# Five-stage decoder: first inputs of the attention stages loaded and normed one stage earlier, first stacks ahead of values, split gate products

## The diff under test

Tiles, weights and rows of mx are allocated ahead of linear attention and loaded during it, those of a1 during the state space stage, those of a2 during a1's MLP. The first norm of a1 (its moments and root) runs at the end of the state space stage, the moments of a2 and the whole first context of a2 (load, norm, turn) during a1's MLP. In each attention stage the first two stacks come ahead of the rest of the set-up (masks, all key slots but one) and of the first values (and, in mx, the first context). a1's first affine is shared by DVE and POOL. In a2 both halves of a block's value products now follow one another. The last stage's gate weights are loaded and split during a2's MLP, and its gate products become three split products each. MLP buffers for parked x and for xh go from two to one.

```diff
 def attention_steps(...):
         for group in before:
             yield from side(group)
+        for _ in range(2):
+            yield from stack()
+            yield from split(True)
+        yield "rest",
+        for group in during:
+            yield from side(group)
         yield "steady",
...
                 sums = [("values", *blocks[at - 2 + part], 1 - part)] if at > 1 - part else []
-                if job.summed and part == 0:
+                if job.pairs:
+                    sums = [("values", *blocks[at - 1], i) for i in range(2)] if part and at else []
+                elif job.summed and part == 0:
                     yield from sums
...
 def softmax_attention(...):
-        for i, tile in enumerate(kst):
+        def slot_made(i):
...
+        slot_made(0)
...
+        def rest_made():
+            if causal: ...        # neg_a, neg_b: the same memsets and affine_selects as before
+            if upper: ...         # kept: the same
+            for i in range(1, k_slots):
+                slot_made(i)
...
+            if part == "rest":
+                rest_made()
...
 def mixed_attention(self, scope):
-        W = {n: self.weight(scope, "weights_landed", f"L0_xattn_{n}", [P, KC, C]) for n in ("Wq", "Wk", "Wv", "Wcq")}
...
+        W, wp, row, ctx = self.mixed     # loaded by load_mixed(), called in linear_attention
...
-            jobs, q_slots, k_slots, tiled, [[("context", 0, i)] for i in range(VG + 1)] + [[("own", 0, i)] for i in range(KC + TB)],
+            jobs, q_slots, k_slots, tiled, [[("own", 0, i)] for i in range(KC)],
+            [[("own", 0, i)] for i in range(KC, KC + TB)] + [[("context", 0, i)] for i in range(VG + 1)], beside, ...
...
 def state_space(...):
+        self.load_inputs("a1")
...
+        for b in range(NB):
+            self.nc.sync.wait_ge(*has("normed", "ss", b))
+            self.nc.sync.dma_start(self.parked[0][...], self.batch(self.X, b)).then_inc(*self.lands(f"x_parked{b}"))
+        v.wait_ge(*has("normed", "ss", 0))
+        self.moments(lambda t: self.X[:, t, :], TB, "first", 0)
+        self.rsqrt(TB, "first", 0)
...
 def block_attention(...):
-            before = whole([(0, ("context", 0, "load", u)) for u in range(2)] + own_of(0, 0, 0, 0, 0)
-                           + [step for u in range(len(groups)) for step in context_of(0, u, 0, 0, 0)]
-                           + values_of(0, 0, *range(4)))
+            before, during = whole(own_of(0, 0, 0, 0, 0)), whole(values_of(0, 0, *range(4)))
...
-            before = whole(first_of(0, 0, 0) + own_of(0, 0, 0, 0, 0) + [step for h in range(NG) for step in values_of(0, h, 0)])
+            before = whole(first_of(0, 0, 0) + own_of(0, 0, 0, 0, 0))
+            during = whole([step for h in range(NG) for step in values_of(0, h, 0)])
...
 def mlp(...):
+        if not last:
+            self.load_inputs("a2")
+            for u in range(2):
+                self.context_load(0, u)
...
+        if last:
+            parts[6] += [("gates", 0), ("gates", 1)]
+            parts[10] += [("gates_split", 0)]
+            parts[12] += [("gates_split", 1)]
+        else:
+            for u in range(2):
+                for at, kind in ((6, "stats"), (8, "norm"), (10, "turn")):
+                    parts[at + u] += [("context " + kind, u)]
...
 def scaled_ffn(...):
-        w1 = self.weight(scope, "w1_landed", "w1_w", [P, KC, FF])
-        w2 = self.weight(scope, "w2_landed", "w2_w", [P, KC, FF])
+        w1, w2 = self.gate_parts
...
-                    self.product(bank[:, :], [(w[:, k, fs], xt[:, k, :]) for k in range(KC)]).then_inc(...)
+                    self.split_product(bank[:, :], [((w[0][:, k, fs], w[1][:, k, fs]), (xh[:, k, :], xl[:, k, :])) for k in range(KC)]
+                                       ).then_inc(...)
```

More of the change, by code:

```diff
@@ L164, in sb, with fence @@
         return scope.enter_context(self.nc.sbuf_tensor(name, shape, dt))
-    def fence(self, *kept):
+    def fence(self, *kept, running=()):
         nc = self.nc
-        flags = [*self.flags.values(), *(b.freed for b in self.banks + self.twins)]
+        flags = [*(f for name, f in self.flags.items() if name not in running), *(b.freed for b in self.banks + self.twins)]
         for eng in (nc.tensor, nc.scalar, nc.vector, nc.gpsimd, nc.sync):
@@ L647, in attention_steps @@
         for block, part in ((-2, 1), (-1, 0), (-1, 1)):
-            yield "values", *blocks[block], part
+            if block == -1 or not jobs[0].pairs:
+                yield "values", *blocks[block], part
         for group in waiting:
@@ new lines, in load_inputs, with groups_of @@
+    def load_inputs(self, tag):
+        sp, inputs = self.nc.sync, self.inputs[tag]
+        for n, tile in inputs.row.items():
+            sp.dma_start(tile, self.a[n].rearrange("(o c) -> o c", o=1).to_broadcast([P, C])).then_inc(*self.lands("inputs_landed", tag))
+        for n, tile in (("wq", inputs.wq), ("wk", inputs.wk), ("wv", inputs.wv), ("li1_w", inputs.wo)):
+            sp.dma_start(tile[:, :, :], self.a[f"{tag}_{n}"]).then_inc(*self.lands("inputs_landed", tag))
+    def groups_of(self, nkb):
+        return [(i0, min(4, nkb - i0)) for i0 in range(0, nkb, 4)]
@@ new lines, in context_root, with context_dve @@
+    def context_root(self, b, u):
+        _, j0, n, kp = self.context_group(u)
+        self.rsqrt(n, "context", b, u, np_=kp)
+    def context_dve(self, b, u, part):
+        v, (tile, j0, n, kp) = self.nc.vector, self.context_group(u)
+        if part == "stats":
+            v.wait_ge(*self.has(f"ct_landed{u % 2}", b, u))
+            self.moments(lambda j: tile[0:kp, j, :], n, "context", b, u, np_=kp)
+        elif part == "norm":
+            self.normalize(lambda j: tile[0:kp, j, :], lambda j: tile[0:kp, j, :], n, "context", b, u, np_=kp)
@@ new lines, in context_turn, with context_turned @@
+    def context_turn(self, ring, b, u):
+        pe, (tile, j0, n, kp) = self.nc.tensor, self.context_group(u)
+        bank = self.take(ring, "context", b, u)
+        pe.wait_ge(*self.empty("context", b, u))
+        pe.wait_ge(*self.has("normed", "context", b, u))
+        for j in range(n):
+            m = pe.transpose(bank[:, P * j:P * j + kp], tile[0:kp, j, :], self.ident[0:kp, 0:kp])
+        m.then_inc(*self.fills("context", b, u))
+    def context_turned(self, b, u):
+        v, (_, j0, n, kp) = self.nc.vector, self.context_group(u)
+        yt, w = self.inputs["a2"].yn[b % 2], P * (n - 1) + kp
+        v.wait_ge(*self.full("context", b, u))
+        v.tensor_scalar(yt[:, 0, P * j0:P * j0 + w], self.bank("context", b, u)[:, 0:w], self.col("a2_lny_g"), self.col("a2_lny_b"),
+                        ALU.mult, ALU.add).then_inc(*self.frees("context", b, u))
+        if u == len(self.groups_of(CB)) - 1:
+            v.wait_ge(*self.freed("context", b, u))
+            v.tensor_copy(yt[:, 0, CTX:CTXE], yt[:, 0, CTX - 1:CTX]).then_inc(*self.up("context_made", b))
@@ L1501, in block_attention @@
         xh = xb if cross else sb("xh", [P, TB, C])
[L1502 to L1507, removed]
+        groups = self.groups_of(nkb)
         last_job = lambda b: NG * b + NG - 1
@@ L1522, in job @@
                 y_after=lambda: [self.full("residual", tag, b - len(ys), TB - 1)] if b >= len(ys) else [],
-                needs={("own", b, "turn", KC - 1), *([("context", b, "end", len(groups) - 1)] if cross else [])})
+                needs={("own", b, "turn", KC - 1), *([("context", b, "end", len(groups) - 1)] if cross and b else [])})
         jobs = [job(b, h) for b in range(NB) for h in range(NG)]
@@ L1576, in pe_part @@
             elif part == "context" and i == "turn":
[L1577 to L1584, removed]
+                self.context_turn(self.spare, b, u)
             elif part == "value":
@@ L1649, in dve_part @@
                 m.then_inc(*self.frees("own", b, u))
[L1650 to L1670, removed]
+            elif part == "context" and i == "turn":
+                if u == 0 and b >= 2:
+                    v.wait_ge(*self.full("value", b - 2, NG - 1, len(groups) - 1))
+                    v.wait_ge(*self.full("k", last_job(b - 2), len(KEY_CUTS) - 1))
+                self.context_turned(b, u)
+            elif part == "context" and i != "end":
+                self.context_dve(b, u, i)
             elif part == "finish" and i != "residual":
@@ L1684, in pool_part @@
                 g.wait_ge(*has("normed", "first", b))
-                for t in range(TB):
+                for t in range(TB if b else TB // 2):
                     g.tensor_tensor(x[:, t, :], x[:, t, :], row["L1_xattn_ln1_g"], ALU.mult).then_inc(*up("scaled", b))
@@ L1738, in attention_blocks @@
             if not cross:
-                self.fence()
+                nc.vector.wait_ge(*self.has("affine_made", 0))
+                self.moments(lambda t: self.X[:, t, :], TB, "a2", 0)
+                self.rsqrt(TB, "a2", 0)
```

(82 more changed lines are left out.)

183 lines of the change are left out of this document (107 added, 76 removed).

## What the kernel has to compute

```
x = layernorm(x + linear_attention(x))
x = layernorm(x + mixed_attention(x, ctx))      # causal self attention + attention over ctx, 16 heads of 16
x = layernorm(x + experts_ffn(x))
x = layernorm(x + state_space(x))
x = layernorm(x + two_blocks(x, ctx))           # a1: masked self attention + MLP, a2: attention over ctx + MLP,
                                                # 16 heads of 32, norms ahead of x and ctx in each
h = silu(x @ w1.T * s1) * (x @ w2.T * s2)       # 256 -> 1024
h = gelu(h @ h1.T * ..);  h = gelu(h @ h2.T * ..)   # 1024 -> 1024
x = layernorm(x + h @ w3.T * ..)                # 1024 -> 256
```

## The kernel as it stood

| | |
|---|---|
| median of 3 runs | 4295.47 us (4291.03 to 4319.25) |
| the profiled execution | 4302.12 us, its span 4300.9 us |
| busy | PE 85%, DVE 53%, PEld 50%, ACT 38%, POOL 23% |
| mean granted TensorE clock | 0.887 |

### Its profile

One profiled execution on the slowest core, in us unless ns is written; L12 is line 12 of the kernel. 1 busy time (PEld: TensorE's weight loads), 2 busy tenths in 40 slices (PEclk: granted clock), 3 DMA queues, 4 the chain that ended last, 5 costly groups with the idle time before them and its releaser, 6 DMA issues. The chain is left out here.

```text
span 4300.9 us, 58733 instructions
## 1 busy us (share of the span) xinstructions
PE 3672.1 (85%) x22060; PEld 2143.0 (50%) x22060; DVE 2263.7 (53%) x4083; ACT 1655.6 (38%) x3025; POOL 969.1 (23%) x1022
## 2 busy tenths in 40 slices
PE   6679999999997974688877488999999996799998
PEld 4433444444433752345546344555555544576767
DVE  6647667566672345444435356666676534434332
ACT  1125546546464211233334124545545454222222
POOL 1100000000001011233233314554545453200000
PEclk9857989979997986789988769999999998899999
DMA  1111211212110401434421152433434311121211
GB/s 35 33 44 44 61 36 45 52 40 63 35 47 22 151 6 48 66 59 62 64 44 50 47 70 44 63 57 55 66 51 64 56 24 63 55 74 54 64 59 59
DMA packets 144194, 229.41 MB, mean 53 GB/s; under 512 B 40868, under 2 KB 90792, under 8 KB 140840
## 3 DMA queue, kind: packets, MB, share of 16 engines
q1 hardware_dynamic: 143912, 225.65, 25.2%
HBM read 99.39 MB, written 8.91 MB: 25 GB/s over the span
## 5 line engine op out<-in xcount | busy, mean ns | idle before, releaser
L897 DVE TENSOR_REDUCE a_mp<-bank 128x1 f32<-128x384 f32 (+2 forms) x1280 | 704.4, 591 | 485.7 <-PE bank L755 478.1
L863 ACT ACTIVATE a_p<-bank 128x512 f32<-128x512 f32 (+1 forms) x1088 | 594.3, 596 | 686.1 <-PE bank L780 667.9
L863 ACT ACTIVATE mx_p<-bank 128x512 f32<-128x512 f32 (+3 forms) x1088 | 548.9, 557 | 500.0 <-PE bank L780 279.2
L897 DVE TENSOR_REDUCE mx_mp<-bank 128x2 f32<-128x768 f32 (+4 forms) x640 | 597.8, 956 | 271.2 <-PE bank L755 163.9
L933 POOL TENSOR_TENSOR a_pair<-a_p 128x512 f32<-128x512 f32 x384 | 489.0, 1304 | 513.3 <-ACT a_p L863 513.3
L755 PE MATMUL bank<-a_ks,a_qs 96*128 96x384 f32 (+2 forms) x1280 | 449.3, 422 | 77.4 <-issue 56.2
L780 PE MATMUL bank<-a_qs,a_ks 98*128 98x512 f32 (+1 forms) x1088 | 427.7, 460 | 40.0 <-DMA a_qs<-a_mt 24.9
L755 PEld LDWEIGHTS bank<-a_ks,a_qs 96*128 96x128 f32 x1280 | 258.0, 203 | 234.1 <-issue 137.4
L201 POOL TENSOR_TENSOR rs<-ve,neghalf 128x4 f32<-128x4 f32 (+2 forms) x80 | 77.4, 968 | 1304.9 <-DVE ve L196 1261.5
L780 PE MATMUL bank<-mx_qs,mx_ks 50*128 50x512 f32 (+3 forms) x1088 | 351.9, 505 | 20.6 <-DMA mx_qs<-mx_mt 13.0
L755 PE MATMUL bank<-mx_ks,mx_qs 48*128 48x384 f32 (+4 forms) x1280 | 324.7, 448 | 11.8 <-issue 7.4
(11 more groups left out here) (293 smaller groups left out, 5557.0 us busy)
## 6 DMA issues: line engine op xcount, KB each, us to landing
sf_raw<-in_h_w SPq DMA_DIRECT2D x64, 512.0 KB, 3.5
a_ks<-a_kh SPq DMA_DIRECT2D x96, 192.0 KB, 4.5
ex_w<-in_L_ffn_w SPq DMA_DIRECT2D x16, 1024.0 KB, 5.0
a_qs<-a_qh SPq DMA_DIRECT2D x64, 256.0 KB, 5.9
mx_ks<-mx_kh SPq DMA_DIRECT2D x192, 48.0 KB, 2.1
a_ks<-a_kl SPq DMA_DIRECT2D x48, 192.0 KB, 5.2
mx_qs<-mx_qh SPq DMA_DIRECT2D x128, 64.0 KB, 2.2
mx_rec<-mx_flat SPq DMA_DIRECT2D x128, 64.0 KB, 2.0
```

Source lines behind the costliest of these rows:

```text
L863: act.activation(probs[place % len(probs)][0:kp, q0:T], self.bank(part, n, kb, h)[0:kp, q0:T], ACT.Exp, scale=scale).then_inc(*self.frees( ...
L897: v.tensor_reduce(best[:, tiled * j:tiled * j + tiled, i, ci], bank[:, 0:w] if tiled == 1 else bank[:, :, 0:w], AX.X, ALU.max).then_inc(*s ...
```

## Timing with the edit

Change in run time: -2.9%.

The changed kernel takes 4179.17 us (median of 4 runs, 4166.07 to 4184.35), the one before 4297.54 (4 runs). The ratio is 0.9707, with a 95% interval of 0.9686 to 0.9729: 118 us less. The profiled execution is the shortest of the four, with a span of 4164.8 us against 4300.9, so the two profiles lie 136 us apart. It had a mean granted clock of 0.892; the other three runs had 0.884 to 0.888 and took 13 to 18 us more.

What follows compares the result with a forecast made beforehand. TensorE was taken to bound the kernel inside the stages, idling behind serial chains at stage starts. Terms 25 + 30 + 30 - 5 + 12 + 22 = 114 us off gave 4181 us, range 4145 to 4225.

Steps and rivals of the forecast that it cites:

- Main cause: Starts of attention stages and last stage: serial chains idle TensorE on the end's path; time removed comes off nearly whole.
- a2's start: Start of a2: 44 us from first turn to first maxima shrinks by about 23, the chain ahead by 7: 30 us.
- a1's start: Start of a1: some 20 of 39.2 us idle before the first turn go, 10 more by values during stack travel: 30.
- mx's start: Start of mx: of 32 us of idleness and context products before the turn, 5 to 8 stay: about 25 us gained.
- Last stage: Last stage: the 14.3 us wait for loads mostly goes, 12 gained; split gate products gain 27 on paper, 22 after added splits.
- Work moved into a1's MLP: a1's MLP: a2's context work reappears there, where DVE and ACT have room; 5 us allowed as cost.
- The new order of a2's values: Steady part of a2: steady parts keep their work, and the new order of values was priced at nothing.
- The strongest way to the slower side: a2: grouped values delay scores feeding ScalarE about 0.8 us in each of 208 blocks, 166 us, ending at 4350; slower: 0.02.

## Looking back

### Why the prediction held in sum, and where its terms failed

The measured time is 4179.17 us, 118 us under the 4297.54 of before; forecast were 4181 us and 114 us off. The sum held because its misses cancelled, and because the median run gained less than the profiled one, whose terms are judged here.

**Main cause.** TensorE (PE) used to stand behind serial chains at the starts of four stages: mx, a1, a2 and the last. Taking loads, norms and memsets out of these chains shortened them by 79.7 of the profiles' 136 us, in the steps from the stage ahead to the first turned maxima (the transposed row maxima that end a job's first pass) or to the first gate product. The rest is a2's new order of value products, 37.7 us, and the split gate products, 21.4, less 3 in other steps. Putting only a2's first context back lengthened a2's start by 21.6 us and gave back 2.6 ahead of it. Putting the old order of first stacks, values and masks back at all three attention starts cost 21.8 us in these steps, and the whole kernel took 4199.8 us, 21 more. That these chains lie on the path that sets the end, and that the work moved into the stage ahead costs next to nothing there (a1's MLP with the whole first context in it: 99.8 us, without it 99.3), was argued and is shown by these steps; the whole kernel with a2's context put back took 4189.5 us, 10 more, with an interval that overlaps.

**a1's start, 30 us forecast.** 23.4 measured: 13.4 before the first turn (transpose of the normed x), where 20 were expected, and 10.0 of the 10 us of values hidden in the stack's journey. The first norm, half an affine on two engines and the second norm are still a chain: PE idles 25.9 us ahead of the turn.

**a2's start, 30 us forecast.** 31.9 measured: 9.7 in the chain ahead of the first turn and 22.2 behind it, against 7 and 23.

**mx's start, 25 us forecast.** 11.7 measured (10.6 to 16.7 over all kernels with the changed start); this term was mis-sized. Two things were overlooked. The 23.3 us of idleness ahead of mx's first product include the end of linear attention: its last output is normed only at 175.0 us in the changed kernel, 5 us after its last product, and DVE and GpSimd then clear tiles until the turn at 177.5. And what was put behind the first stacks did not fit into their journey, a wait of 7.4 us in the kernel before: six memsets of 0.91 us on DVE hold up the values, 7.25 us of context products follow, and the first maxima come 31.6 us after the turn though they wait for nothing else. DVE in the changed kernel (start, duration):

```profile
191.68 0.75 DVE L910 SCALAR_TENSOR_TENSOR mx_kl<-bank,cols,mx_kh 128x512 fp32r<-128x512 f32 x1 [4.66 <-ACT mx_kh L870]
192.70 0.91 DVE L689 MEMSET mx_ks<- 32x1024 f32 x1 [0.27 <-issue]
...
198.61 0.91 DVE L689 MEMSET mx_ks<- 32x1024 f32 x1 [0.27 <-DVE mx_ks L689]
199.56 1.09 DVE L1171 TENSOR_TENSOR mx_vs<-bank,mx_rows 128x256 f32<-128x256 f32 x3
```

With the old order mx's first turned maxima came 5.5 us later still.

**Last stage, 12 us forecast for its loads and 22 for its split gate products.** 12.7 and 21.4 measured. With plain float32 gate products the stage took 22.7 us more. The time of 0.222 us a split pass, read from ten microseconds of the same stage, carried over.

**Work moved into a1's MLP, 5 us forecast.** It cost 0.5 there. a2's MLP, for which nothing was put down, grew by 7.1, of which splitting the gate weights made 4.8 (108.7 us without it, 113.5 with it). The remaining 2.3 were not traced.

**The new order of a2's values, priced at nothing.** This is the step that failed most: the prediction held that the steady parts keep their work, and they do, but the same products take less time in the new order. It is worth 37.7 us, the largest single piece. With the two halves of a block's value products apart again and all else as in the changed kernel, a2's steady part (all between its first and last turned maxima) took 979.2 us against 940.6 and the kernel 4216.95 us. The strongest way to the slower side, scores held back by 0.8 us in each of 208 blocks, did not happen at all: the stage is bound by TensorE, busy 931.05 of 977.9 us before, and not by ScalarE, whose exponentials waited for scores 397.3 us before and 337.3 after.

How it gains is shown in the main. Value products and sums of weights write 32 output rows; all others are called wide here, and nearly all of them write 65 or 128. Each break between the kinds costs about 0.11 us on leaving the narrow ones and 0.09 on entering, and a group of two or more wide products right behind the break takes 0.10 longer (two scores 0.57 against 0.47 behind maxima). Eight value products in one group, with the sums of weights behind half of the groups, bring the unbroken narrow runs from 320 to 201 and the wide groups behind them from 244 to 125: an estimate of 36 us from these pitches and counts, where PE's busy time fell by 41.2. The Trainium skill, "TensorEngine Tiling (Array Packing)", section "Key Properties", says: "Changing tiling mode (not just tile) drains the TensorE". The pitches of 0.46 us with a narrow product behind and 0.57 with a wide one agree with that, though no run here shows that these products run in another tiling mode, or isolates a drain from other costs of the switch.

The place decides how many breaks are saved. The same groups issued at the next block's start leave 241 narrow runs and took 971.5 us in the steady part; issued right behind the scores they leave 281 and took 975.4. PE also idled more there, 53.1 and 55.4 us against 46.9 in the kernel before. By breaks and idle time together the second should gain next to nothing, as it did (2.9 us); the first should gain 15 and gained 6.8, and what takes the other 8 us stays open. That tiles come free earlier is not the reason: ScalarE never waited for value products, and the group right behind the scores frees them earliest and gains least.

Two misses upward (mx and a1, 20 us too much) and the two in the MLPs (2.6 together) stand against the 37.7 of the values and 7 us in smaller steps. In the profiles this leaves the sum 22 us short of the 136 measured. The medians lie 118 apart, 18 less than the profiles, so that the forecast meets the median within 2 us is luck. The profiled run is the lucky one of four: mx's middle, which no kernel changed, took 1077.2 us in it at a granted clock of 0.86 and 1082.0 to 1095.3 in six others, the four slowest of them at 0.84.

### What to carry to other kernels

Read each stage's start in the timeline as a chain of its own, from the last product of the stage ahead to the first product of the steady part, and list what in it needs the stage ahead. Everything else can be made one stage earlier: a2's first context took 19 us off its start, net, and cost a1's MLP 0.5. What is put behind a transfer must be shorter than the transfer on every engine it uses; in mx, 17 us of memsets, values and context were put behind a wait of 7. In a stage bound by TensorE, count how often narrow products (32 output rows) and wide ones alternate, and try several places for a narrow group, as place changed more here than size.

### What the runs showed of the hardware that was not expected

- Four float32 products of 256 columns onto 32 output rows take 0.46 us to the next start when another narrow product follows and 0.57 when a wide one does; eight take 0.89 and 1.00. The time is in no wait of the profile, as PE counts as busy throughout.
- Two wide products for maxima take 0.36 us (median) ahead of other wide products and 0.45 ahead of narrow ones. Two score products take 0.57 us right behind narrow products and 0.47 behind maxima.
- Three split passes in place of one float32 product of 512 columns save 22.7 us over 128 products, 0.18 us each.
- TensorE's granted clock changes many times at the start of mx. In the kernel before it falls to 0.50, the 1.2 GHz level, in the idle time before the first product at 192.0 us, stands at 1.00, 2.4 GHz, between 200 and 210, when PE is busy 7.35 of 10 us, and is back at 0.50 in the 220s, after ten microseconds with PE busy for 2.60. From 290 to 370 it is 0.50 throughout, though PE is busy for all of the last ten of these. The clock is the third column from the right:

```profile
180.00:190.00 10.00, 0.00 (x0) 0.00 (x0) 4.17 (x5) 0.00 (x0) 5.09 (x6) 0.50 0.53 162
200.00:210.00 10.00, 7.35 (x37) 5.80 (x36) 4.66 (x9) 0.69 (x1) 0.00 (x0) 1.00 0.01 2
210.00:220.00 10.00, 2.60 (x14) 1.71 (x12) 1.00 (x2) 0.69 (x1) 0.00 (x0) 0.72 0.41 98
220.00:230.00 10.00, 7.27 (x32) 3.02 (x30) 6.95 (x11) 0.00 (x0) 0.00 (x0) 0.50 0.08 21
360.00:370.00 10.00, 10.00 (x60) 3.99 (x58) 8.06 (x10) 4.53 (x10) 0.00 (x0) 0.50 0.17 37
```
